# Merging the inverse blocks of a delta rule by 32x32 and 64x64 products, with VectorE's block transposes

**Profile.** One profiled execution on the slowest core, in us unless ns is written; L12 is line 12 of the kernel. 1 busy time (PEld: TensorE's weight loads), 2 busy tenths in 40 slices (PEclk: granted clock), 3 DMA queues, 4 the chain that ended last, 5 costly groups with the idle time before them and its releaser, 6 DMA issues.

```text
span 3053.7 us, 48132 instructions
## 1 busy us (share of the span) xinstructions
PE 2613.0 (86%) x14892; PEld 1768.6 (58%) x14892; DVE 2021.8 (66%) x6297; ACT 1194.8 (39%) x2194; POOL 382.3 (13%) x284
## 2 busy tenths in 40 slices
PE   3688887878878786899799799799899799899898
PEld 1334343433434344596596596587587587587587
DVE  3658575665748576757757856846856856956955
ACT  0032322313132224445446445445445544544544
POOL 1000000000000001121120220221221211211211
PEclk9889889888979887999899899899899899999899
DMA  4321404032240402201201101111111110210210
GB/s 133 71 63 34 84 22 84 23 73 41 54 74 27 79 23 76 62 1 56 63 2 56 45 20 56 36 29 46 46 29 32 60 29 28 64 29 28 63 29 29
DMA packets 155104, 145.00 MB, mean 47 GB/s; under 512 B 81288, under 2 KB 121808, under 8 KB 154352
## 3 DMA queue, kind: packets, MB, share of 16 engines
q1 hardware_dynamic: 151712, 135.75, 17.9%
q10 hardware_dynamic: 3152, 6.43, 0.6%
HBM read 121.35 MB, written 20.77 MB: 47 GB/s over the span
## 4 chain that ended last, share of the span: by engine, by line
PE 50%; DVE 19%; issue 18%; DMA 6%; SPq 3%; ACT 3%; POOL 1%; DVEq 0%; ACTq 0%; POOLq 0%
PE bank L498 5%; PE bank L893 4%; DMA arena<-scrk 4%; PE bank L903 4%; DVE arena L1639 3%; DVE arena L1581 3%; DVE arena L1637 3%; PE bank L582 2%; PE bank L789 2%; PE bank L570 2%; PE bank L843 2%; SPq L399 2%; PE bank L801 2%; PE bank L806 2%; PE bank L793 2%
## 5 line engine op out<-in xcount | busy, mean ns | idle before, releaser
L903 PEld LDWEIGHTS bank<-wring,arena 128*128 128x128 f32 x2048 | 278.6, 200 | 132.1 <-issue 127.0
L893 PE MATMUL bank<-arena,wring 128*128 128x512 f32 x512 | 299.0, 671 | 44.4 <-ACT arena L1137 44.4
L1137 ACT ACTIVATE arena<-bank,w_b 128x512 f32<-128x512 f32 x256 | 175.0, 687 | 376.0 <-PE bank L893 375.8
L903 PE MATMUL bank<-wring,arena 128*128 128x128 f32 x2048 | 281.6, 284 | 16.8 <-DVE arena L1744 15.9
L1011 ACT ACTIVATE arena<-bank 128x512 f32<-128x512 f32 x136 | 81.3, 597 | 524.2 <-PE bank L570 505.4
L1581 DVE SCALAR_TENSOR_TENSOR arena<-bank,w_convw,arena 128x511 f32<-128x511 f32 (+2 forms) x384 | 255.0, 738 | 28.6 <-ACT arena L1051 28.6
L498 PE MATMUL bank<-w_ident,arena 128*128 128x128 f32 (+2 forms) x1164 | 171.5, 288 | 109.9 <-DVE arena L1321 34.1
L1425 DVE CUSTOM_DVE_ANT_0 bank<-bank,arena 128x128 f32<-128x128 f32 (+3 forms) x512 | 249.2, 492 | 0.0
L1020 ACT ACTIVATE arena<-bank 128x512 f32<-128x512 f32 (+1 forms) x384 | 171.2, 537 | 138.9 <-PE bank L624 137.5
L498 PEld LDWEIGHTS bank<-w_ident,arena 128*128 128x128 f32 (+2 forms) x1164 | 133.2, 139 | 134.1 <-issue 51.5
L597 PE MATMUL bank<-arena 48*128 48x128 bf16 (+3 forms) x512 | 115.7, 324 | 95.1 <-DMA arena<-scrk 47.2
(11 more groups left out here) (267 smaller groups left out, 5014.2 us busy)
## 6 DMA issues: line engine op xcount, KB each, us to landing
wring<-in_w_last SPq DMA_DIRECT2D x66, 512.0 KB, 3.6
arena<-scrw SPq DMA_DIRECT2D x260, 128.0 KB, 3.2
arena<-scrg SPq DMA_DIRECT2D x32, 512.0 KB, 5.6
arena<-scrq SPq DMA_DIRECT2D x108, 64.0 KB
arena<-scrk SPq DMA_DIRECT2D x108, 64.0 KB
scrn<-arena SPq DMA_DIRECT2D x64, 64.0 KB, 1.9
arena<-scrn SPq DMA_DIRECT2D x8, 512.0 KB, 3.8
scrx<-arena SPq DMA_DIRECT2D x8, 512.0 KB, 3.3
```

The lines of the kernel that those rows point to most:

```text
L893: mm(bank[HBANK[f]][:, :], wring[:, e % 2, k * P:(k + 1) * P], xn1T, start=True, stop=True).then_inc(*s["p_fh"].up)
L903: last = mm(bank[OBANK[e]][:, t * P:(t + 1) * P], GH[:, f % 2, t * P:(t + 1) * P], wring[:, e % 2, FC * P + k * D:FC * P + (k + 1) * D], s ...
L1137: fn(GH[:, f % 2, :], bank[HBANK[f]][:, :], ACT.Gelu_apprx_tanh, bias=W["b1"][:, f:f + 1]).then_inc(*s["a_gh"].up)
```

**Old kernel.**

| | before |
|---|---|
| time, median of 3 runs (lowest to highest) | 3054.18 us (3041.69 to 3066.37) |
| the profiled execution's own time | 3055.48 us |
| its span | 3053.7 us |
| TensorE matmuls busy | 2613.0 us (86%) |
| TensorE weight loads busy | 1768.6 us (58%) |
| VectorE busy | 2021.8 us (66%) |
| ScalarE busy | 1194.8 us (39%) |
| GpSimd busy | 382.3 us (13%) |

**Computes.**

```python
def step(S, inp):
    qt, kt, vt, gt, bt = inp
    S = S * jnp.exp(gt)[..., None, None]
    kv = jnp.einsum('bhk,bhkv->bhv', kt, S)
    delta = (vt - kv) * bt[..., None]
    S = S + jnp.einsum('bhk,bhv->bhkv', kt, delta)
    o = jnp.einsum('bhk,bhkv->bhv', qt, S)
    return (S, o)
...
core = gated_delta_rule(q, k, v, g, beta)
```

**Modification.** The inverse of a chunk is merged in four steps. Step 0 multiplies, for each head and each of the two 64x64 diagonal blocks, a 32x32 block of NTr with a 32x32 inverse block; step 1 multiplies the results with the other inverse block; both sit at tile positions of the array, and for head 0 and the first block one wider product takes the place of the small one. Steps 2 and 3 do the same with 64x64 blocks, eight products each. The untransposed inverse blocks, XA, come from three block transposes on VectorE (`tr`, of 32 rows and 256 elements each) and from a fourth in step 1, in place of TensorE's transposes of XT; GpSimd's masking is replaced by one memset of a part of XA in an iteration. `tr` of the next chunk stands ahead of `sdl`, and its step 1 after `so2`. VectorE's last copies of a chunk are signalled for four heads each. ScalarE copies 32 rows twice after step 0 and once after step 1, and 64 rows after step 2.

The removed functions are those shown above; cut to its core, the diff is:

```diff
@@ -163,15 +162,15 @@
...
-    steps = lambda c, *sts: [("inv", c, half, st) for st in sts for half in range(2)] if c < NT else []
-    order += steps(0, 0, 1, 2, 3) + [("cv", 0), ("wfT",)]
+    inv = lambda c, step: [("inv", c, step)] if c < NT else []
+    order += [("tr", 0)] + inv(0, 0) + [("cv", 0)] + inv(0, 1) + [("wfT",)]
     for c in range(NT):
         last = c - 1
-        order += [("sw", c)] + ([("nrm2", last, 0)] if c else []) + steps(c, 4) + [("so1", c), ("kt", c)] + steps(c, 5)
-        order += ([("nrm2", last, 1)] if c else []) + [("sdl", c)] + steps(c + 1, 0) + [("ss", c)]
-        order += ([("ct", last)] if c else []) + steps(c + 1, 1) + [("so2", c), ("nrm0", c)] + steps(c + 1, 2) + [("nrm1", c)]
+        order += [("sw", c)] + ([("nrm2", last, 0)] if c else []) + inv(c, 2) + [("so1", c), ("kt", c)] + inv(c, 3)
+        order += ([("nrm2", last, 1)] if c else []) + ([("tr", c + 1)] if c < NT - 1 else []) + [("sdl", c)] + inv(c + 1, 0) + [("ss", c)]
+        order += ([("ct", last)] if c else []) + [("so2", c), ("nrm0", c)] + inv(c + 1, 1) + [("nrm1", c)]
         if c < NT - 1:
-            order += ([("swo", last)] if c else []) + [("cv", c + 1)] + steps(c + 1, 3)
+            order += ([("swo", last)] if c else []) + [("cv", c + 1)]
...
-        L64 = [cut([4, P]) for _ in range(2)]
-        X = [cut([4 * P]) for _ in range(2)]
-        A = [cut([4 * P]) for _ in range(2)]
+        XA = cut([NT, HV, 2 * BS]); Y32 = cut([HV, BS]); Y64 = cut([HV, 2 * BS])
...
@@ -770,42 +767,48 @@
...
+                def inv(c, step):
                     a0, v0 = INV_A * c, INV_V * c
+                    blocks = [(h, g, 2 * BS * g) for h in range(HV) for g in range(2)]
+                    if step == 0:
                         need("d_xt" if c < 2 else "d_xu", 16 * NB)
+                        need("v_tr", 3 * c + 2)
+                        need(*(("a_inv", a0) if c else ("v_fo", 16)))
+                        if c:
+                            need("v_inv", v0)
+                        for h, g, o in blocks:
+                            if h + g == 0:
+                                mm(bank[2][:, 0:BS], NTr[0:BS, c, 0, :], XA[0:BS, c, 0, 0:BS], start=True, stop=True)
+                                continue
+                            last = mm(bank[2 + g][o + BS:o + 2 * BS, BS * h:BS * h + BS], NTr[o:o + BS, c, h, o + BS:o + 2 * BS],
+                                      XA[o:o + BS, c, h, 0:BS], start=True, stop=True, tile_position=(o, o + BS))
+                    elif step == 1:
+                        need("a_inv", a0 + 2)
+                        for h, g, o in blocks:
+                            if h + g == 0:
+                                mm(bank[2][:, HV * BS:(HV + 1) * BS], Y32[BS:2 * BS, 0:4, :].rearrange("p a b -> p (a b)"),
+                                   XT[BS:2 * BS, c, 0, BS:2 * BS], start=True, stop=True, tile_position=(BS, 0))
+                                continue
+                            last = mm(bank[2 + g][o:o + BS, (HV + h) * BS:(HV + h + 1) * BS], Y32[o + BS:o + 2 * BS, h, :],
+                                      XT[o + BS:o + 2 * BS, c, h, o + BS:o + 2 * BS], start=True, stop=True, tile_position=(o + BS, o))
+                    elif step == 2:
+                        need("g_z", 1)
+                        need("v_tr", 3 * c + 3)
+                        need("v_inv", v0 + 2)
+                        mm(bank[2][:, 0:64], NTr[0:64, c, 0, :], XA[0:64, c, 0, :], start=True, stop=True, tile_position=(0, 0))
+                        for h in range(1, HV):
+                            last = mm(bank[2][64:P, 64 * h:64 * h + 64], NTr[0:64, c, h, 64:P], XA[0:64, c, h, :],
+                                      start=True, stop=True, tile_position=(0, 64))
                     else:
+                        need("a_inv", a0 + 4)
+                        mm(bank[3][:, 0:64], Y64[64:P, 0:2, :].rearrange("p a b -> p (a b)"), XT[64:P, c, 0, 64:P],
+                           start=True, stop=True, tile_position=(64, 0))
+                        for h in range(1, HV):
+                            last = mm(bank[3 - h // 4][0:64, 64 * h:64 * h + 64], Y64[64:P, h, :], XT[64:P, c, h, 64:P],
+                                      start=True, stop=True, tile_position=(64, 0))
+                            if h == 3:
+                                last.then_inc(*s["p_inv"].up)
+                    last.then_inc(*s["p_inv"].up)
 
                 def sw(c):
...
@@ -837,7 +840,7 @@
                     for i in range(2):
...
-                        need(f"v_inv{i}", INV_V * (c + 1))
+                        need("v_inv", INV_V * c + 3 + i)
...
@@ -1092,15 +1095,19 @@
...
+                def inv(c, step):
+                    cols = lambda g, k: bank[2 + g][:, HV * BS * k:HV * BS * (k + 1)].rearrange("p (a b) -> p a b", a=HV)
+                    if step < 3:
+                        act.wait_ge(*s["p_inv"].at(b, INV_P * c + step + 1, late))
+                    if step == 0:
+                        for g in range(2):
+                            rows = slice(2 * BS * g + BS, 2 * BS * g + 2 * BS)
+                            fn(Y32[rows], cols(g, 0)[rows], ACT.Copy).then_inc(*s["a_inv"].up)
+                    elif step == 1:
+                        rows, right = slice(2 * BS, 3 * BS), slice(3 * BS, 4 * BS)
+                        fn(XT[rows, c, :, right], cols(1, 1)[rows], ACT.Copy).then_inc(*s["a_inv"].up)
+                    elif step == 2:
+                        fn(Y64[64:P].rearrange("p a b -> p (a b)"), bank[2][64:P, :], ACT.Copy).then_inc(*s["a_inv"].up)
 
                 def so1(c):
...
@@ -1219,16 +1226,11 @@
...
-                def inv(c, half, st):
-                    if st == 0:
-                        pool.wait_ge(*s["v_prep"].at(b, 2 * c + half + 1))
-                        if c == 0:
-                            pool.wait_ge(*s["v_cv"].at(b, NQKV))
-                            pool.wait_ge(*s["a_qkv"].at(b, NQKV))
-                        else:
-                            pool.wait_ge(*s[f"p_inv{half}"].at(b, INV_P * (c - 1) + 2))
-                        tt(L64[half], NTr[:, c, 4 * half:4 * half + 4, :], W["blk"][:].unsqueeze(1).broadcast_to((P, 4, P)),
-                           ALU.mult).then_inc(*s["g_L"].up)
+                def zeros(c):
+                    if c == 0:
+                        pool.wait_ge(*s["v_cv"].at(b, NQKV))
+                        wait_alone(pool, *s["a_qkv"].at(b, NQKV))
+                        nc.gpsimd.memset(XA[0:BS, :, :, BS:2 * BS].rearrange("p c h n -> p (c h) n"), 0.0).then_inc(*s["g_z"].up)
...
@@ -1642,18 +1644,26 @@
...
+                def blocks_turned(c):
+                    dve.wait_ge(*s["d_xt" if c < 2 else "d_xu"].at(b, 16 * NB, late))
+                    if c == 0:
+                        dve.wait_ge(*s["a_qkv"].at(b, NQKV, late))
+                    for k in (0, 2, 1):
+                        rows, cols = slice(BS * k, BS * k + BS), slice(BS * (k % 2), BS * (k % 2) + BS)
+                        v.transpose(XA[rows, c, :, cols], XT[rows, c, :, BS * k:BS * k + BS]).then_inc(*s["v_tr"].up)
+
+                def inv(c, step):
+                    up = s["v_inv"]
+                    if step == 1:
+                        dve.wait_ge(*s["p_inv"].at(b, INV_P * c + 2, late))
+                        block = bank[2][0:BS, HV * BS:2 * HV * BS].rearrange("p (a b) -> p a b", a=HV)
+                        v.transpose(XA[BS:2 * BS, c, :, 0:BS], block).then_inc(*up.up)
+                        v.tensor_copy(XT[0:BS, c, :, BS:2 * BS], block).then_inc(*up.up)
+                    elif step == 3:
+                        for i in range(2):
+                            dve.wait_ge(*s["p_inv"].at(b, INV_P * c + 4 + i, late))
+                            v.tensor_copy(XT[0:64, c, 4 * i:4 * i + 4, 64:P],
+                                          bank[3 - i][0:64, 256 * i:256 * i + 256].rearrange("p (a b) -> p a b", a=4)).then_inc(*up.up)
 
                 def sw(c):
...
-INV_P, INV_V, INV_A = 6, 3, 4
+INV_P, INV_V, INV_A = 5, 4, 4
```

More of the change, by code:

```diff
@@ L57 @@
     "upto": ([P, P], F32), "after": ([P, P], F32), "ones": ([P, P], F32),
-    "blk": ([P, P], F32), "floor": ([P, 4 * P], F32), "pick": ([P, 2, 32], F32),
+    "floor": ([P, 4 * P], F32), "pick": ([P, 2, 32], F32),
 }
@@ L62 @@
 MIDDLE = ("gate0", "up0", "down0", "sg", "su", "sd", "pick")
-LATE = ("Wqkvz", "Wba", "convw", "r1", "ge1", "ue1", "de1", "sel1", "rf", "b1", "b2", "upto", "after", "ones", "blk",
-        "floor")
+LATE = ("Wqkvz", "Wba", "convw", "r1", "ge1", "ue1", "de1", "sel1", "rf", "b1", "b2", "upto", "after", "ones", "floor")
 EARLY = tuple(n for n in WEIGHTS if n not in MIDDLE + LATE)
@@ L316, in build @@
             p_rf v_lm a_fe v_wf v_glink p_wfT v_wfT p_qkv a_cv v_tap v_cv a_qkv a_sq p_ss v_sse g_rr v_st v_scan a_gam g_gam p_kk v_prep
-            v_sub p_z a_sz p_vt a_vb p_inv0 p_inv1 v_inv0 v_inv1 a_inv0 a_inv1 g_L
```

(16 more changed lines are left out.)

**Outcome.** Run time went down by 3.5%.

| | before | after |
|---|---|---|
| time, median (lowest to highest) | 3060.27 us (3041.69 to 3066.90), 4 runs | 2944.75 us (2942.43 to 2956.49), 4 runs |
| ratio, 95% interval | | 0.9646 (0.9617 to 0.9675) |
| span of the profiled execution | 3053.7 us | 2954.7 us |
| TensorE matmuls busy | 2613.0 us | 2509.5 us |
| VectorE busy | 2021.8 us | 2024.2 us |

A forecast was written before the change was run, and what follows sets the result against it. TensorE was taken to set the pace among the chunks, until VectorE's order binds. Net 1.2 us a chunk times 32 (38 us) plus 24 us ahead of the first recurrence made 62 us: 2992 us, between 2925 and 3065.

The forecast's parts named there:

- TensorE's shorter merge: Merge of one chunk on TensorE: 6.8 us in place of 9.2, 2.4 us less a chunk, since TensorE sets the pace there.
- the price of the small products: Merge instructions on TensorE: small ones some 60 ns, 64x64 ones some 95, 3.8 + 3.0 = 6.8 us; a guess.
- What VectorE gives back: Each chunk: VectorE's added transposes and perhaps tile-shape switching cut the 2.4 us gain to net 1.2 us.
- the wait on VectorE's transposes: Ahead of step 0: three block transposes, about 0.42 us each, queue on VectorE; TensorE waits about 1 us.
- switching tile shapes: TensorE in the merge: switching between tile shapes may cost some more; no separate size given.
- The stretch ahead of the first recurrence: Bare 12 us chain before the chunks: loses a transpose and a mask, about 3 us in each of eight iterations, 24 us.
- The way to slower that was named: Merge: small products stay at 99 ns, others 121; chunk needs 10.2 us plus waits, about 3095 us; slower by over 1%: 0.15.

**Why the prediction was right in direction and short in size.**

The prediction named 2992 us and faster; the measured 2944.75 us lies in its range, but the gain, 3.5% or about 110 us, is nearly twice the 62 us that were forecast: 1.2 us in each of 32 chunks and 3 us ahead of the chunks in each of eight iterations.

**The main cause is TensorE's shorter merge, at nearly one to one.** Among the chunks TensorE is busy without a break, and the merge of one chunk takes it 4.5 us in place of 9.2. With every product of the merge issued twice, and nothing else changed, a chunk takes 23.10 us in place of 18.77 and the kernel 1.021 times the one before: all of the gain goes. So the mask that GpSimd no longer makes, ScalarE's smaller copies and VectorE's part in the transposes bring nothing by themselves among the chunks. (That this kernel ended above the one before is in part the doubled products ahead of the first deltas, at the lower clock; the chunk is the cleaner measure.)

**The step that failed is the price of the small products.** The prediction put an instruction of a 32x32 product at 60 ns and one of a 64x64 product at 95, and the merge at 6.8 us. They take 21 and 68 ns, and the merge 4.5 us. The nearest rows it had, 99 ns for products with eight moving columns and 121 ns for those of 64 rows, all load 128 columns of weights; with 128 weight columns put back in the 64x64 products an instruction takes about 119 ns again, and the chunk 1.03 us more. So weight columns, which the rows the forecast went by never varied, are most of it for the 64x64 products; for the 32x32 ones weight and moving columns became small together and were not told apart. A smaller part is the order: with the small products ordered so that neighbours sit at one position of the array, an instruction takes 32 ns, at two positions in turn 21 ns, worth 0.7 us a chunk. The Trainium skill, page "TensorE: Matmul & The Clock Gate", section "The mechanism", says that weight loads overlap with running matmuls only where they use different row groups; the trace agrees in direction, with those 11 ns, but rows, columns and PSUM bank changed together here.

**What VectorE gives back was right in sum and not in its parts.** The prediction took 1 us a chunk off for the wait on VectorE's transposes and, by its net of 1.2 us, 0.2 us for switching tile shapes. Between the chunks 3.58 of 4.7 us arrived, so 1.1 us was lost: 0.39 us of waiting for the copies, about 0.3 for the transposes, and most of the rest in the full products behind tiled ones, those on a part of the array (1.98 us where others of the kind take 1.79, twice). So the wait on the transposes was a third of what was expected, and a wait for copies that was not expected made up for it: that the sum agrees is luck. VectorE's three transposes take 1.36 us, against 1.26 estimated from a copy of 256 elements. The net gain of a middle chunk is 3.6 us and not 1.2.

**The stretch ahead of the first recurrence was mis-told.** The prediction expected 3 us less from a transpose and a mask that leave this chain. In the iteration compared, from landing to first deltas it went from 14.55 to 12.3 us, 2.25 us less (over all eight iterations from 13.8 to 12.4 us in the mean), and the first deltas then took 3.44 us in place of 1.98. So at the end of these deltas 0.8 us of gain was left in that iteration and none in the mean of the eight (16.0 us from the landing before, 16.1 after). The reason is TensorE's clock, which the prediction did not treat. It falls in both kernels when TensorE has waited for the blocks (in the kernel before in seven of eight iterations); before, the full products that follow run at full clock 5.6 us after the landing, while after, the small and 64x64 products with their waits go by at the lower clock until the first deltas have run, 15.7 us after the landing (granted clock over 14.5 us from the landing 0.53 to 0.57, where the kernel before had 0.79 to 0.93). With four full products put into the gap ahead of the merge the clock was full throughout in two of eight iterations; in four more it was full for the merge and fell about when the deltas began. In most iterations the deltas started about 9 us after the landing, and the kernel took 0.9546 of the time before in place of 0.9646. At the full clock the deltas start 8.7 us after the landing there, and 12.3 us in the one iteration of the kernel before in which the clock held until they began: 3.6 us, near the 3 us forecast. So the chain was read about rightly, and the clock took its gain. With such products the change could have brought about 1% more.

**The account of one iteration** (12.1 us): 2.25 ahead of the first deltas, 1.6 from there to the second chunk (of which the slow deltas take back 1.5), 3.6 in each of the two middle stretches, 1.1 in the last chunk. This iteration is not quite the mean: over seven iterations the gain is 13.9 us each, of which 10.7 lie behind the landing of the blocks and 3.2 ahead of it, where no merge runs. There three of the seven iterations of the kernel before took 122 to 123 us and the other four, like all of the kernel after, 114 to 119. Why is open; this part of the gain is not shown to be the merge's. Of the 99.0 us by which the two profiled executions differ, the seven iterations are 97.4.

**The way to slower that was named**, small products that stay at 99 ns and others at 121, did not come near: they take 21 and 68 ns.

**What to carry to other kernels.**

Where TensorE is busy throughout a stage, price a small product by its weight columns as well as its moving ones, and take a row for the very shape or measure it: rows with 128 weight columns overstated a 32x32 product nearly fivefold. Try an order of small products in which neighbours sit at different positions of the array; here it took 21 ns in place of 32. After such a change look at the granted clock of the stage: here less work for TensorE, in small pieces between waits, went with the lower clock just where the chain is bare.

**What had not been expected of the hardware.**

- A stream of 32x32 float32 products in two row groups in turn ran at 0.62 us for 30 instructions, 21 ns each, and at one tile position at 32 ns. The Trainium skill, page "TensorE: Matmul & The Clock Gate", section "Wait — 56ns, not 53.3ns?", gives about 25 ns as the least distance from start to start. At one position the starts lie about 30 ns apart, which agrees; at two in turn they lie 25 and 7 ns apart, 17 ns in the mean over 30 recorded instructions, which is less, and here the measurement decides. (The 21 ns are the same stretch from end to end, with the change from the product ahead.)
- TensorE's clock (third figure from the end; 1.00 is 2.4 GHz, 0.50 is 1.2 GHz). In the windows of the kernel after, TensorE does nearly nothing for 3.3 us; then the merge of the first chunk runs at a granted clock near the lower of the two levels, 1.2 GHz, though the engine counts as busy for almost all of the time, and the clock rises at the end of the full 128x128 deltas:

```profile
2171.40:2174.70 3.30, 0.17 (x2) 0.00 (x0) 1.99 (x6) 2.32 (x5) 0.00 (x0) 1.00 0.78 126
2174.70:2180.30 5.60, 5.55 (x76) 4.34 (x76) 1.29 (x3) 2.80 (x7) 0.00 (x0) 0.56 0.69 205
2180.30:2189.40 9.10, 9.07 (x53) 8.16 (x52) 4.01 (x8) 1.19 (x2) 0.00 (x0) 0.52 0.01 2
2189.40:2196.00 6.60, 6.60 (x105) 6.30 (x105) 3.54 (x6) 1.94 (x5) 1.87 (x2) 1.00 0.00 0
```

The kernel before idles longer, 5.7 us, and its clock is back sooner, with full products right behind the gap:

```profile
2218.30:2224.00 5.70, 0.01 (x1) 0.00 (x0) 2.51 (x12) 3.35 (x5) 0.00 (x0) 0.91 0.46 100
2224.00:2230.00 6.00, 5.94 (x28) 5.71 (x29) 0.00 (x0) 2.11 (x4) 1.49 (x2) 0.52 0.79 209
2230.00:2238.50 8.50, 8.26 (x70) 7.50 (x69) 3.43 (x8) 3.35 (x9) 1.06 (x1) 1.00 0.01 2
```

Why the clock fell in six iterations in spite of the added products, early in one and later in the others, and whether it is the products' size or the short waits between the steps that keeps it low, was not tried.
